# First feed-forward of a two-layer transformer: the routing weight scales the gate ahead of the second matmul, and all experts add up in one PSUM bank

**Profile.** How to read it: one execution, slowest core, us unless ns; L and a number is a source line. 1 busy time by engine, 2 the same in 40 slices (tenths; PEclk the granted TensorE clock), 3 DMA queues, 4 the chain that set the end, 5 groups by cost and what they waited for, 6 DMA issues and landing times.

```text
span 334.0 us, 6265 instructions; the slowest of 8 cores (327.7 to 334.0 us)
## 1 busy us (share of the span) xinstructions
PE 278.6 (83%) x1960; PEld 212.7 (64%) x1960; DVE 216.9 (65%) x577; ACT 173.2 (52%) x422; POOL 76.6 (23%) x70
## 2 busy tenths in 40 slices
PE   2796785859989495958977959999899999999995
PEld 2531362636547284644756836767598989999995
DVE  0537458476965568767898776656993477656554
ACT  2366655924796642435587583356663243333331
POOL 1232026373665143433333330200000010000000
PEclk9998797797999969769899997999999999999999
DMA  7997000000000000000000000000000000000000
GB/s 194 302 325 246 1 0 2 0 0 3 1 1 2 0 1 3 0 0 3 0 2 2 2 0 2 1 2 0 1 2 2 2 1 33 0 2 1 3 0 33
DMA packets 2080, 9.81 MB, mean 29 GB/s; under 512 B 240, under 2 KB 384, under 8 KB 1536
## 3 DMA queue, kind: packets, MB, share of 16 engines
q1 hardware_dynamic: 2048, 9.41, 8.8%
HBM read 8.88 MB, written 0.52 MB: 28 GB/s over the span
## 4 chain that ended last, share of the span: by engine, by line
PE 65%; DVE 17%; issue 7%; ACT 4%; DMA 2%; POOL 2%; DVEq 1%; SPq 0%; ACTq 0%; POOLq 0%
PE ps L659 17%; PE ps L448 8%; PE ps L574 7%; PE ps L450 6%; PE ps L449 6%; PE ps L483 4%; DVE x L975 4%; PE ps L508 2%; DMA pt<-vo 2%; PE ps L622 2%; PE ps L526 2%; PE ps L602 2%; PE ps L498 2%; DVE work L962 2%; PE ps L611 1%
## 5 line engine op out<-in xcount | busy, mean ns | idle before, releaser
L768 ACT ACTIVATE work<-ps 128x512 f32<-128x512 f32 x64 | 38.5, 602 | 66.4 <-PE ps L450 64.7
L659 PEld LDWEIGHTS ps<-w_sb,work 128*128 128x128 f32 x512 | 65.1, 191 | 9.0 <-issue 4.9
L659 PE MATMUL ps<-w_sb,work 128*128 128x128 f32 x512 | 67.6, 277 | 2.3 <-DVE x_in L994 2.3
L983 DVE SCALAR_TENSOR_TENSOR work<-work,ps 128x512 f32<-128x512 f32 x64 | 42.5, 681 | 22.0 <-ACT work L768 21.9
L1047 POOL TENSOR_TENSOR work<-work 128x512 f32<-128x512 f32 x32 | 40.6, 1274 | 58.9 <-ACT work L756 58.8
L574 PEld LDWEIGHTS ps<-w,work 128*128 128x128 f32 x256 | 35.4, 208 | 13.9 <-issue 12.1
L574 PE MATMUL ps<-w,work 128*128 128x128 f32 x256 | 38.3, 297 | 6.3 <-POOL work L1047 4.7
L975 DVE SCALAR_TENSOR_TENSOR x<-ps,r,x 128x128 f32<-128x128 f32 x128 | 35.9, 342 | 6.6 <-PE ps L574 5.6
L753 ACT ACTIVATE work<-work 128x512 f32<-128x512 f32 x32 | 20.2, 632 | 35.5 <-DVE work L962 35.4
L1021 POOL TENSOR_TENSOR rs<-vv,minus_half 128x4 f32<-128x4 f32 (+1 forms) x8 | 9.4, 1175 | 112.0 <-DVE vv L838 104.6
L448 PE MATMUL ps<-in_lo,w_hi 128*128 128x512 f32 x48 | 25.1, 522 | 8.1 <-DVE x L975 4.5
(11 more groups left out here) (135 smaller groups left out, 471.6 us busy)
## 6 DMA issues: line engine op xcount, KB each, us to landing
work<-w SPq DMA_DIRECT2D x1, 2048.0 KB, 16.5
w_sb<-w SPq DMA_DIRECT2D x1, 2048.0 KB, 24.8
work<-w10T SPq DMA_DIRECT2D x1, 1024.0 KB, 11.0
w<-w20T SPq DMA_DIRECT2D x1, 1024.0 KB, 19.5
ex<-qk SPq DMA_DIRECT2D x1, 512.0 KB, 3.4
ctx_t<-ctxT SPq DMA_DIRECT2D x2, 256.0 KB, 8.1
x_in<-x SPq DMA_DIRECT2D x2, 256.0 KB, 9.1
pt<-vo SPq DMA_DIRECT2D x1, 512.0 KB, 7.7
```

The source lines that it names most:

```text
L659: mm = pe.matmul(BANK[yb][:, P * s:P * s + P], s1[:, j % 4, P * s:P * s + P], w21_sb[:, j, :], start=(c == 0 and s == 0), stop=(c == C1 - ...
L768: act.activation(th1[:, j % 2, :], BANK[b], ACT.Tanh, scale=0.5).then_inc(th1_ready[t], 1)
L983: dve.scalar_tensor_tensor(out=s1[:, j % 4, :], in0=th1[:, j % 2, :], scalar=1.0, in1=BANK[hb], op0=ALU.add, op1=ALU.mult).then_inc(free[h ...
```

**Starting point.**

| | before |
|---|---|
| time, median of 3 runs (lowest to highest) | 335.38 us (334.97 to 335.64) |
| profiled execution, span of the slowest core | 334.0 us (cores: 327.7 to 334.0) |
| TensorE matmul busy | 278.6 us (83%) |
| VectorE busy | 216.9 us (65%) |
| ScalarE busy | 173.2 us (52%) |
| GpSimd busy | 76.6 us (23%) |
| chain that ended last | TensorE 65%, VectorE 17%, issue 7%, ScalarE 4%, DMA 2%, GpSimd 2% |

**Reference program.**

```python
def _swiglu(h):
    x_glu = jnp.minimum(h[..., ::2], LIMIT)
    x_lin = jnp.clip(h[..., 1::2], LIMIT, LIMIT)      # a constant: LIMIT
    return x_glu * jax.nn.sigmoid(ALPHA * x_glu) * (x_lin + 1.0)
...
route = jnp.sum(jax.nn.one_hot(idx, E, dtype=t.dtype) * w[..., None], axis=-2)
def step(acc, p):
    w1, b1, w2, b2, r = p
    h = jnp.einsum('bth,ih->bti', t, w1) + b1
    s = _swiglu(h)
    y = jnp.einsum('bti,hi->bth', s, w2) + b2
    return (acc + r[..., None] * y, None)
acc, _ = jax.lax.scan(step, jnp.zeros_like(x), (mlp1_w, mlp1_b, mlp2_w, mlp2_b, route_e))
return x + acc
```

**Patch.** The routing weight is applied to the activations, which lie transposed (features on partitions, tokens along the free axis), so each token's weight has to stand on all 128 partitions. The transposed weights `rT` (16 x 512) are written to memory and read back, two experts at a time, as a row broadcast to 128 partitions (512 KB a load, eight loads a tile) into two buffers, which are the first layer's key weights A_hi and A_lo, no longer needed by then. GpSimd multiplies g0 with those weights (`gr`); VectorE computes (tanh + 1) times that product (`s0`); ScalarE does the tanh alone, into th0. The bias matmul `rb` opens bank 7, the 64 matmuls of the 16 experts' `y0` add to it, and VectorE adds the bank to x1 once per tile (`acc0`). `h0` alternates between banks 5 and 6. The scratch of s0 overlaps the second feed-forward's th1 and s1. The string BEHIND is another one.

```diff
--- before.py
+++ after.py
@@ -42,7 +42,7 @@
 E0, K0 = 16, 4
 E1, K1, F1 = 8, 2, 512
 C1 = F1 // P
-BIASED = 3
+RBC = 2
 EPS = 1e-5
 ALPHA, LIMIT = 1.702, 7.0
 LOW = -3.0e38
@@ -102,19 +102,18 @@
 
     steps = []
     for e in range(E0 + 3):
-        if 0 <= e - 3:
-            steps += [("acc0", e - 3)]
-        if e - 3 == BIASED - 1:
-            steps += [("rT", 0)]
         if e < E0:
             steps += [("h0", e)]
+        if e == 1:
+            steps += [("rT", 0), ("rbc", 0), ("rbc", 1), ("rb", 0)]
         if 0 <= e - 1 < E0:
+            steps += [("gr", e - 1)]
+            if e % RBC == 0 and 1 < e // RBC + 1 < E0 // RBC:
+                steps += [("rbc", e // RBC + 1)]
             steps += [("s0", e - 1)]
         if 0 <= e - 2 < E0:
             steps += [("y0", e - 2)]
-        if e - 3 == BIASED - 1:
-            steps += [("rb", 0)]
-    return steps
+    return steps + [("acc0", 0)]
 
 
 def second_keys():
@@ -182,7 +181,7 @@
 EXPERTS = [step for experts in (first_experts(), second_experts()) for t in range(TILES) for step in of(t, experts)]
 
 
-BEHIND = "0000000000000000000000000000000000000000000000000000000000040020000000933230107000010004500000100400057000a0514215041122410005042201601222101081553132657000030303426334344142b230z"
+BEHIND = "00000000000000000000000000000000000000000000000000000000000000000105002010126111021100101000n11105000620040k30413221415500110434200113501300106123634054a10112300351913044251968250"
 
 
 def woven():
@@ -197,15 +196,15 @@
 SCHEDULE = woven()
 
 
-TURNS = [s for s in first_experts() if s[0] in ("h0", "y0")]
-
 
 def banks_of(name, j, t=0):
 
-    if (name, j) in TURNS:
-        return [5 + TURNS.index((name, j)) % 3]
-    if name in ("rT", "rb"):
-        return banks_of("y0", BIASED - 1)
+    if name == "h0":
+        return [5 + j % 2]
+    if name == "rT":
+        return [7]
+    if name == "y0":
+        return [7] if j == E0 - 1 else []
     if name == "k0":
         return [j % 2]
     if name == "v0":
@@ -326,7 +325,7 @@
         in_hi = [sb("in_hi", [P, TILE], F32R), op_hi]
         in_lo = [sb("in_lo", [P, TILE], F32R), op_lo]
         tz = sb("tz", [P, SUBS, D])
-        rT = sb("rT", [E0, TILE])
+        rT = per_tile("rT", [E0, TILE])
         kp = sb("kp", [P, H0, TILE])
         vp = sb("vp", [P, ROWS, TILE])
         ex = sb("ex", [P, 2, 2 * TILE])
@@ -339,7 +338,10 @@
         V1, qT, o1, oT = vp[:, 0:2, :], vp[:, 2, :], vp[:, 3, :], vp[:, 4, :]
         ex1 = [ex[:, 0, :], ex[:, 1, :], vp[:, 6:8, :].rearrange("p a n -> p (a n)")]
 
-        g0, s0, th1, s1 = work[:, 0:3, :], work[:, 3:6, :], work[:, 6:8, :], work[:, 8:12, :]
+        g0, th0, th1, s1 = work[:, 0:3, :], work[:, 3:6, :], work[:, 6:8, :], work[:, 8:12, :]
+        s0 = work[:, 6:9, :]
+        rbc = [a[:, :, :].rearrange("p h d -> p (h d)").bitcast(F32) for a in (A_hi, A_lo)]
+        r_rows = [nc.dram_tensor(f"r_rows_{t}", [E0, TILE], F32, kind="Internal").ap() for t in range(TILES)]
         raw10, raw11 = work[:, 0:4, :], work[:, 4:12, :]
         raw11_in, W11 = raw11.rearrange("p a (b f) -> p (a b) f", f=P), E1 * C1 // SUBS
 
@@ -385,9 +387,12 @@
         route_step = sems("route_step")
         gexp_done = sems("gexp_done")
         route_ready = sems("route_ready")
-        tanh_done = sems("tanh_done")
-        th0_ready = sems("th0_ready")
-        s0_ready = sems("s0_ready")
+        r_written = sems("r_written")
+        rbc_loaded = [sem(f"rbc_loaded_{i}") for i in range(2)]
+        th0_ready = sem("th0_ready")
+        gr_ready = sem("gr_ready")
+        s0_ready = sem("s0_ready")
+        y0_done = sem("y0_done")
         th1_ready = sems("th1_ready")
 
         def wait_full(eng, b, name, j, t):
@@ -435,7 +440,22 @@
             sp.dma_start(w21_sb[:, :, :], w21).then_inc(loaded["w21"], 16)
 
             for name, j, t in SCHEDULE:
-                if name == "store":
+                if name == "rT":
+
+                    wait_emptied(sp, banks_of(name, j, t)[0], name, j, t)
+                    sp.dma_start(r_rows[t], rT[t][:, :]).then_inc(r_written[t], 16)
+                elif name == "rbc":
+
+                    if j == 0:
+                        sp.wait_ge(r_written[t], 16)
+                    chunk = E0 // RBC * t + j
+                    if chunk < 2:
+                        wait_full(sp, banks_of("k0", H0 - 1)[0], "k0", H0 - 1, 1)
+                    if chunk >= 2:
+                        sp.wait_ge(gr_ready, RBC * (chunk - 1))
+                    part = r_rows[t][RBC * j:RBC * j + RBC, :].rearrange("(o e) n -> o (e n)", o=1)
+                    sp.dma_start(rbc[chunk % 2], part.broadcast_to([P, RBC * TILE])).then_inc(rbc_loaded[chunk % 2], 16)
+                elif name == "store":
 
                     wait_emptied(sp, banks_of("y1", E1 * C1 - 1, t)[0], "y1", E1 * C1 - 1, t)
                     sp.dma_start(out[t], acc[t][:, :, :]).then_inc(stored, 16)
@@ -550,13 +570,12 @@
                 elif name == "rb":
 
                     wait_emptied(pe, banks_of("rT", 0)[0], "rT", 0, t)
-                    wait_free(pe, b, name, j, t)
                     if t == 0:
                         pe.wait_ge(loaded["b20"], 16)
-                    for s in range(SUBS):
-                        mm = pe.matmul(BANK[b][:, P * s:P * s + P], rT[:, P * s:P * s + P], b2r[:, :],
-                                       start=True, stop=True, skip_group_check=True)
-                    mm.then_inc(full[b], 1)
+                    yb = banks_of("y0", E0 - 1)[0]
+                    for s in range(SUBS):
+                        pe.matmul(BANK[yb][:, P * s:P * s + P], rT[t][:, P * s:P * s + P], b2r[:, :],
+                                  start=(s == 0), stop=False, skip_group_check=True)
                 elif name == "h0":
                     if j == 0:
                         pe.wait_ge(split_ready[t], 1)
@@ -566,14 +585,14 @@
                     mm3(BANK[b], w10_hi[:, j, :], w10_lo[:, j, :], in_hi[t][:, :],
                         in_lo[t][:, :]).then_inc(full[b], 1)
                 elif name == "y0":
-                    pe.wait_ge(s0_ready[t], j + 1)
-                    wait_free(pe, b, name, j, t)
+                    pe.wait_ge(s0_ready, E0 * t + j + 1)
                     if t == 0 and j == 0:
                         pe.wait_ge(prep_a, 3)
-                    for s in range(SUBS):
-                        mm = pe.matmul(BANK[b][:, P * s:P * s + P], s0[:, j % 3, P * s:P * s + P], w20[:, j, :],
-                                       start=True, stop=True, skip_group_check=True)
-                    mm.then_inc(full[b], 1)
+                    yb = banks_of(name, E0 - 1)[0]
+                    for s in range(SUBS):
+                        mm = pe.matmul(BANK[yb][:, P * s:P * s + P], s0[:, j % 3, P * s:P * s + P], w20[:, j, :],
+                                       start=False, stop=(j == E0 - 1), skip_group_check=True)
+                    mm.then_inc(full[yb] if j == E0 - 1 else y0_done, 1)
                 elif name == "v1":
 
                     wait_free(pe, b, name, j, t)
@@ -741,19 +760,18 @@
                     act.activation(gd[t][:, :, 0:n], gd[t][:, :, 0:n], ACT.Exp).then_inc(gexp_done[t], 1)
                 elif name == "rT":
                     wait_full(act, b, name, j, t)
-                    act.activation(rT[:, :], BANK[b][0:E0, :], ACT.Copy).then_inc(free[b], 1)
+                    act.activation(rT[t][:, :], BANK[b][0:E0, :], ACT.Copy).then_inc(free[b], 1)
                 elif name == "h0":
 
                     wait_emptied(act, b, name, j, t)
-                    if j >= 3:
-                        wait_full(act, banks_of("y0", j - 3)[0], "y0", j - 3, t)
-                    elif (j, t) == (1, 0):
+                    n = E0 * t + j
+                    if n >= 3:
+                        act.wait_ge(s0_ready, n - 2)
+                    elif n == 1:
 
                         act.wait_ge(w11_split, 1)
-                    act.activation(s0[:, j % 3, :], g0[:, j % 3, :], ACT.Tanh,
-                                   scale=ALPHA / 2).then_inc(tanh_done[t], 1)
-                    act.wait_ge(tanh_done[t], j + 1)
-                    act.activation(s0[:, j % 3, :], s0[:, j % 3, :], ACT.Copy, bias=1.0).then_inc(th0_ready[t], 1)
+                    act.activation(th0[:, j % 3, :], g0[:, j % 3, :], ACT.Tanh,
+                                   scale=ALPHA / 2).then_inc(th0_ready, 1)
                 elif name == "v1":
                     copy_out(b, V1[:, j, :], name, j, t)
                 elif name == "q1":
@@ -897,11 +915,6 @@
                     dve.wait_ge(bias_added[t], 2)
                     flat = x3[t][:, :, :].rearrange("p s d -> p (s d)")
                     dve.tensor_tensor(flat, BANK[1], flat, ALU.add).then_inc(free[1], 1)
-                elif name == "rb":
-                    wait_full(dve, b, name, j, t)
-                    wait_emptied(dve, banks_of("y0", BIASED - 1)[0], "y0", BIASED - 1, t)
```

(48 more changed lines are left out.)

**Estimate beforehand.** The prediction took TensorE to bound the kernel; 10 us gained less 6.5 us of exposed round trip gave 3.5 us net gain, 332 us, range 325 to 341 (faster 0.55, same 0.09, slower 0.36).

**After the run.** Change in run time: +4.5%.

The changed kernel took 350.01 us (median of 4 runs, 349.45 to 352.42) against 335.18 us for the kernel before on the same chip (334.69 to 335.64): 4.5% slower, ratio 1.0452 with a 95% interval of 1.0403 to 1.0502. Its profiled execution took 348.9 us on the slowest core.

A forecast was written before the change was run, and what follows sets the result against it.

The forecast's parts named there:

- TensorE bounds the kernel: Whole kernel: TensorE busy 39.28 of 40 us from 240 us on; only its idle time between about 60 and 200 us can pay.
- The round trip's length: Start of each tile: store, broadcast load and two products take 9.4 us from the transpose on.
- The store, taken as up to 3.4 us: Store of the transposed weights: no longer than a 512 KB load, which took 3.4 us.
- the exposed wait: TensorE before each tile's first second-matmul: 2 us left in tile 0, about 4.5 us exposed in tile 1.
- three first matmuls and the bias: Tile 1's start: only these, at 1.3 us per first matmul, stand before the wait, leaving about 4.5 us exposed.
- its case against: Both tiles: broadcast loads take 7.7 us, VectorE's next layer norm queues behind the first product, 341 us; slower given 0.36.
- The forecast gain, 10 us: TensorE's path: 7.2 us of waits for sums vanish, some 3 us back from waits behind GpSimd and layer norms.
- the price: VectorE's 32 new products: 681 ns each, 21.8 us against 35.9 us of removed sums, giving back 14 us.
- freed engine time: VectorE gives back 14 us, ScalarE loses the 20.2 us "+1" pass; an expert's chain goes from 3.3 to 2.7 us.

**Why the prediction was wrong.**

The kernel became 4.5% slower where a gain of 1% was forecast. The main cause is the round trip of the routing weights through memory, behind which the ordered lists of TensorE, VectorE and GpSimd stand still at the start of a tile. With the store and all loads left out, and everything else as changed, the kernel took 339.3 us (a single execution; 340.8 as the median of all six) where the kernel before took 337.9: 0.4 to 0.9% more instead of 4.5%, so the round trip costs 12 to 14 of the 15 us. With them left out in the second tile alone it was 1.5% slower than before: that tile carries about 10 of them. With only the first two of eight loads in each tile it was still 3.7% slower: most of it is the latency at the start, and a share of the later loads is not shown.

- That TensorE bounds the kernel, with nearly all of its idle time before 200 us, was right. Behind the delay the work runs as before: the last second matmul of the first feed-forward came 16 us later (213.7 against 197.7 us), the end 15 us later.

- The round trip's length came out nearly right, in part by luck: 9.4 us predicted from the transpose to the first second matmul, 11.0 measured in tile 1 (144.77 to 155.74 us). The store, taken as up to 3.4 us, cost 1.7; the way out of PSUM over ScalarE, 1.75 us from the transpose's end to the store (145.37 to 147.12 us), was left out, and the product on VectorE took 1.66 us and not 0.7.

- The step that failed first is the one from that length to the time: the exposed wait. I priced it as TensorE's idle time at two places, 2 + 4.5 = 6.5 us; the round trip cost 12 to 14. TensorE's own waits before the first second matmuls were 4.4 and 5.4 us. The prediction set three first matmuls and the bias against the wait of tile 1, but in the changed list two of the three stand ahead of the transpose, and TensorE waits another 1.8 us for the transposed weights before the bias. VectorE, too, waits in order. In tile 1 it stood 8.1 us before the first product (0.8 us with the loads left out), and the layer norm of the other tile's attention, ready to run at about 143.6 us, began at 159.84 us; the transpose it feeds came at 167.44 instead of 145.62 us. Of the 17.0 us between sum and norm 11.2 are there without the round trip too, so the new order put the norm behind tile 1's first products and the round trip added 5.8 us. The prediction had named this queueing only in its case against, with loads of 7.7 us, and priced that at 341 us; the loads took 3.6 to 5.8 us and the kernel 350. With that norm, its transpose, the query matmul and one first matmul moved ahead of the first product, the round trip kept, the kernel was 2.7% slower than before instead of 4.5%: 6 us come back. Nor did the prediction ask when the round trip can start: tile 1's routing weights were ready at 140.0 us, and the transpose came at 144.77, behind two first matmuls and the sum of tile 0 (142.87 us), which empties its bank. No run gave it another bank with the loads in place.

- TensorE's clock is a part of the loss that the prediction left out, and not the round trip's alone. Averaged over the eight cores of the profiled executions, the same 1,960 matmuls took 283.0 us instead of 274.9, 8 us more. With the store and loads left out they took 280.2, on a chip where the kernel before ran 2.7 us longer; so, by estimate, 3 to 5 of the 8 us are there without the round trip. From 120 to 160 us the granted clock was 0.72 against 0.80 before. The middle matmul of a first matmul took 0.40 us at 134.18 us, the 2.4 GHz level; at 149.26 us, behind TensorE's 1.8 us wait for the transposed weights, and again at 158.01 us, behind the 5.4 us wait, it took 0.63 us, the 1.2 GHz level. It had fallen before the long wait, and the next matmul at 0.40 us was at 161.42. In the kernel before one took 0.63 us too, at 146.93 us behind a 4.0 us wait, and 0.40 again at 152.10.

- The forecast gain, 10 us, was wrong in full. With the new arithmetic, no loads, and the steps in the order of the kernel before, the kernel took 338.0 us against 338.6, ratio 0.9984 (0.995 to 1.0017), and in the new order it was no faster either (339.3 against 337.9). Two steps failed. First the price: the product on VectorE was put at the 681 ns of one that reads PSUM; it took 912 ns in the mean, 29.2 us instead of 21.8, because it slows beside GpSimd's work. One took 2.74 us, its end 0.54 us behind that of GpSimd's weight split; another took 0.99 us, its end 0.55 us behind that of GpSimd's product, while a copy out of PSUM that ran inside the same product kept its 0.67 us:

```profile
79.20 1.26 POOL L1066 TENSOR_TENSOR work<-work,A_hi 128x512 f32<-128x512 f32 x1 [6.45 <-DMA A_hi<-r_rows]
80.42 2.34 POOL L1045 TENSOR_TENSOR w_lo<-work,w_hi 128x1024 fp32r<-128x1024 f32 x1
80.56 2.74 DVE L979 SCALAR_TENSOR_TENSOR work<-work 128x512 f32<-128x512 f32 x1 [12.69 <-POOL work L1066]
...
84.83 1.29 POOL L1066 TENSOR_TENSOR work<-work,A_lo 128x512 f32<-128x512 f32 x1 [0.39 <-DVE work L973]
85.08 0.67 DVE L836 COPY vp<-ps 128x512 f32<-128x512 f32 x1
85.68 0.99 DVE L979 SCALAR_TENSOR_TENSOR work<-work 128x512 f32<-128x512 f32 x1
```

  The Trainium skill, in "SBUF — State Buffer", section "SBUF: two separate sides", says that VectorE and GpSimd share a pair of memory ports which one of them holds for a whole instruction, and that a VectorE operation with two SBUF inputs needs that pair. The trace agrees: beside the same product of GpSimd's the copy with its input in PSUM (L836) keeps 0.67 us and the product with both inputs in SBUF (L979) ends after GpSimd's; its 32 runs take 640 ns at the least, 681 in the median and 2,741 at the most. The 679 ns of the product that reads PSUM (L991) say nothing here: it starts at 220 us, when GpSimd is all but idle. That the port is the cause is the page's word; the runs show only the overlap.

- Second, freed engine time was counted as time on the path. What TensorE had waited for the weighted sums and GpSimd, 11.9 us, came back as 12.8 us behind VectorE's product in the kernel with the old order and no loads. Before, VectorE never waited for a product of GpSimd's: TensorE took GpSimd's result directly, and the sums came later. Now the last step of the chain is VectorE's, so GpSimd's 1.3 us sit in VectorE's list as well, in front of layer norms that TensorE needs. TensorE's waits for those norms were 12.4 us in all before (6.9 + 5.5) and 16.3 (9.5 + 6.8) in that kernel.

- What the new order itself costs is open. For the new arithmetic without the round trip the two orders took 1.004 (1.009 by the median of all executions) and 0.998 of the time of the kernel before, and the first has no interval. One thing differs in the traces: in the new order TensorE waits at the start of a tile for the routing weights and their transposed copy, 3.5 and 2.8 us in all; before, it waited 0.4 us at that transpose and not at the bias. No run tested it. The old arithmetic in the new order was 5.2% slower, which shows that an order can't be moved to other work, and nothing on its share here.

**What to carry to other kernels.**

When a value has to go through memory in a kernel whose engines follow fixed lists, price the latency on every engine that waits for it, not on the bounding one alone: ask what stands behind the first waiting step in each list, and move ahead of it what does not need the value. Here the same round trip cost 6 us less with a layer norm and its transpose, the query matmul and one first matmul moved. Then leave the trip out before blaming a wait on it: part of what looked like its cost, 6.8 of 12.7 us in one place and 11.2 of 17.0 in another, was still there. Engine time saved off the path was worth nothing here, and counts for nothing in a forecast until a wait of the bounding engine is named that goes away and no other takes its place; and moving the last step of a chain from one engine to another moves the wait into that engine's list.

**What the runs showed of the hardware.**

In the second tile the broadcast load of 512 KB was issued 1.7 us after the store of 32 KB and took 3.6 us to land. In the first tile the load took 5.8 us (73.26 to 79.06 us), so two loads of the same shape differ by a factor of 1.6; what makes the difference was not looked into. In both tiles a second load of the same size was issued 0.4 us behind.

A VectorE product with both inputs in SBUF, 0.68 us in the median, took 0.99 to 2.74 us where GpSimd was already at work, and ended about 0.55 us after GpSimd's instruction did. Averaged over 32 of them that was a third more time (912 against 681 ns). GpSimd's products grew as well, from 1,274 ns in the mean before to 1,391.

An instruction with a single SBUF tensor as input can be hit too. The layer norm's four subtract-and-scale instructions took 3.54 us beside two products of GpSimd's in the kernel before, and 1.10 us in the kernel with the old order and no loads.
